# Routed experts: a 512-column unit for four slot tiles, scatter-adds straight into the output, and the last products released tile by tile

## The edit

An expert with four tiles does each chunk's gate and up matmuls in one unit of 512 columns, and ScalarE and VectorE work on 512 columns at once; one with five keeps two halves of 320. The semaphores count a wide unit as two. `sums` and the copy to `out` are gone: the residual is stored to `out`, the indirect DMAs add to `out` with a bounds check that drops rows from 2048 on, and no spare rows are filled. In the last chunk each tile's down matmuls release that tile's product by themselves.

```diff
             sp.dma_start(gate_sb[:, :, 0:EXPERTS], router.rearrange("(dc p) e -> p dc e", p=P)).then_inc(gate_landed, 16)
-            sp.dma_start(sums[0:B * C, :].rearrange("(t p) d -> p t d", p=P), residual[:, :, :]).then_inc(stored, 16)
-            sp.dma_start(sums[B * C:, :].rearrange("(t p) d -> p t d", p=P), residual[:, 0:SLOTS // P, :]).then_inc(stored, 16)
+            sp.dma_start(out.rearrange("b c t -> (b c) t").rearrange("(t p) d -> p t d", p=P), residual[:, :, :]).then_inc(stored, 16)
             for quarter in range(4):
                 tiles = slice(quarter * TILES // 4, (quarter + 1) * TILES // 4)
                 sp.wait_ge(ln.norm_done, tiles.stop)
                 sp.dma_start(xn_rows.rearrange("(t p) d -> p t d", p=P)[:, tiles, :], xn[:, tiles, :]).then_inc(stored, 16)
             for r in range(routing.RING):
                 sp.dma_start(routing.raw[:, r, :], weights[r, :, :]).then_inc(routing.raw_landed[r], 16)
-            sp.wait_ge(stored, 6 * 16)
+            sp.wait_ge(stored, 5 * 16)
             for r in range(routing.RING):
                 sp.wait_ge(routing.raw_landed[r], 16)
 
...
-        units = []
-        for m in range(CHUNKS):
-            for s in range(2):
-                units += [("gate", m, s), ("up", m, s)]
-                if 0 <= m - FIRST_TURN < ST:
-                    units += [("turn", m - FIRST_TURN, s)]
-        bank_of = {u: n % 3 for n, u in enumerate(units)}
-        assert len(units) % 3 == 0
         PAIRS, TURNS = 2 * CHUNKS, 2 * ST
+
+        class Plan:
+
+
+            def __init__(self, tiles):
+                self.tiles, self.parts = tiles, 1 if tiles * P <= T else 2
+                self.width, self.weight = tiles * P // self.parts, 2 // self.parts
+                self.units = []
+                for m in range(CHUNKS):
+                    for s in range(self.parts):
+                        self.units += [("gate", m, s), ("up", m, s)]
+                        for h in self.turns(m, s):
+                            self.units.append(("turn", m - FIRST_TURN, h))
+                self.bank_of = {u: n % 3 for n, u in enumerate(self.units)}
+
+            def turns(self, m, s):
+                if not 0 <= m - FIRST_TURN < ST:
+                    return ()
+                return (s,) if self.parts == 2 else (0, 1)
+
+            def cols(self, s):
+                return slice(s * self.width, (s + 1) * self.width)
...
                     for r in range(RING):
                         load(RING * i + r, r)
                 sp.wait_ge(added, 16 * ST * EXPERTS)
-                for part in range(4):
-                    rows = slice(part * B * C // 4, (part + 1) * B * C // 4)
-                    sp.dma_start(out.rearrange("b c t -> (b c) t")[rows, :], sums[rows, :]).then_inc(out_stored, 16)
-                sp.wait_ge(out_stored, 4 * 16)
-
         @block.gpsimd
...
                         pool.wait_ge(y_done, ST * e + j + 1)
-                        pool.indirect_dma_start(sums, bass.IndirectOffsetOnAxis(rows, 0), y[:, j, :], None, compute_op=ALU.add).then_inc(added, 16)
+                        pool.indirect_dma_start(out_rows, bass.IndirectOffsetOnAxis(rows, 0), y[:, j, :], None, bounds_check=B * C - 1, oob_is_err=False, compute_op=ALU.add).then_inc(added, 16)
 
...
-                def expert(e, tiles):
-                    half = tiles * P // 2
+                def expert(e, plan):
                     for m in range(CHUNKS):
                         c = CHUNKS * e + m
-                        for s in range(2):
-                            p = PAIRS * e + 2 * m + s
-                            act.wait_ge(gate_full, p + 1)
+                        for s in range(plan.parts):
+                            done, cols = plan.pairs(e, m, s), plan.cols(s)
+                            act.wait_ge(gate_full, done)
                             if not (is_first(e) and m == 0):
-                                act.wait_ge(mult_done, p - 1)
-                            act.activation(silu[:, s, 0:half], unit_ps[:, bank_of["gate", m, s], 0:half], ACT.Silu).then_inc(silu_done, 1)
-                            act.wait_ge(mult_done, p + 1)
+                                act.wait_ge(mult_done, done - 2)
+                            act.activation(silu[:, cols], unit_ps[:, plan.bank_of["gate", m, s], 0:plan.width], ACT.Silu).then_inc(silu_done, plan.weight)
+                            act.wait_ge(mult_done, done)
                             if not (is_first(e) and m < 2):
                                 act.wait_ge(down_done, c - 1)
-                            act.activation(inter_hi[:, m % 2, s * half:(s + 1) * half], inter[:, s, 0:half], ACT.Copy).then_inc(ihi_done, 1)
-                            if has_next(e) and ("turn", m - FIRST_TURN, s) in bank_of:
-                                turn_high(e + 1, m - FIRST_TURN, s, bank_of["turn", m - FIRST_TURN, s])
+                            act.activation(inter_hi[:, m % 2, cols], inter[:, cols], ACT.Copy).then_inc(ihi_done, plan.weight)
+                            if has_next(e):
+                                for h in plan.turns(m, s):
+                                    turn_high(e + 1, m - FIRST_TURN, h, plan.bank_of["turn", m - FIRST_TURN, h])
                             if s == 0 and (has_next(e) or m + AHEAD < CHUNKS):
                                 split(c + AHEAD, (m + AHEAD) % RING, CHUNKS // RING * e + (m + AHEAD) // RING)
...
-                def expert(e, tiles):
-                    half = tiles * P // 2
+                def expert(e, plan):
+                    tiles = plan.tiles
                     for m in range(CHUNKS):
                         c = CHUNKS * e + m
-                        for s in range(2):
-                            p = PAIRS * e + 2 * m + s
-                            dve.wait_ge(silu_done, p + 1)
-                            dve.wait_ge(up_full, p + 1)
+                        for s in range(plan.parts):
+                            done, cols = plan.pairs(e, m, s), plan.cols(s)
+                            dve.wait_ge(silu_done, done)
+                            dve.wait_ge(up_full, done)
                             if not (is_first(e) and m == 0):
-                                dve.wait_ge(ilo_done, p - 1)
-                            dve.tensor_tensor(inter[:, s, 0:half], silu[:, s, 0:half], unit_ps[:, bank_of["up", m, s], 0:half], ALU.mult).then_inc(mult_done, 1)
-                            dve.wait_ge(ihi_done, p + 1)
-                            cols = slice(s * half, (s + 1) * half)
-                            dve.tensor_tensor(inter_lo[:, m % 2, cols], inter[:, s, 0:half], inter_hi[:, m % 2, cols].bitcast(F32), ALU.subtract).then_inc(ilo_done, 1)
-                            if has_next(e) and ("turn", m - FIRST_TURN, s) in bank_of:
-                                turn_low(e + 1, m - FIRST_TURN, s, bank_of["turn", m - FIRST_TURN, s])
+                                dve.wait_ge(ilo_done, done - 2)
+                            dve.tensor_tensor(inter[:, cols], silu[:, cols], unit_ps[:, plan.bank_of["up", m, s], 0:plan.width], ALU.mult).then_inc(mult_done, plan.weight)
+                            dve.wait_ge(ihi_done, done)
+                            dve.tensor_tensor(inter_lo[:, m % 2, cols], inter[:, cols], inter_hi[:, m % 2, cols].bitcast(F32), ALU.subtract).then_inc(ilo_done, plan.weight)
+                            if has_next(e):
+                                for h in plan.turns(m, s):
+                                    turn_low(e + 1, m - FIRST_TURN, h, plan.bank_of["turn", m - FIRST_TURN, h])
                             if s == 0 and (has_next(e) or m + AHEAD < CHUNKS):
                                 split(c + AHEAD, (m + AHEAD) % RING)
                     dve.wait_ge(y_ready, 1)
-                    dve.wait_ge(down_done, CHUNKS * (e + 1))
                     if not is_first(e):
                         dve.wait_ge(added, 16 * ST * e)
                     for j in range(tiles):
+                        if j < tiles - 1:
+                            dve.wait_ge(tile_out, (ST - 1) * e + ST - tiles + 1 + j)
+                        else:
+                            dve.wait_ge(down_done, CHUNKS * (e + 1))
                         last = ST - j if j == tiles - 1 else 1
                         dve.tensor_scalar(y[:, j, :], out_ps[:, j, :], routing.slot_weight[:, bass.ds(e * ST + j, 1)], None, ALU.mult).then_inc(y_done, last)
...
                     for j, kind in enumerate(("gate", "up")):
-                        bank_free(e, (kind, m, s))
-                        bank = bank_of[kind, m, s]
+                        bank_free(e, plan, (kind, m, s))
+                        bank = plan.bank_of[kind, m, s]
                         for k, (w, x) in enumerate(((gu_hi, x_hi), (gu_lo, x_hi), (gu_hi, x_lo))):
                             for dc in range(TC):
```

(94 more changed lines are left out.)

## The computation

```python
def _L1_ffn_ref(x, gate_kernel, w0_kernel, w1_kernel, wo_kernel):   # 8 experts, 2 per token, MLP = 1024
    gate_logits = jnp.einsum('bsd,de->bse', x, gate_kernel)
    top_k_weights, top_k_indices = jax.lax.top_k(gate_logits, TOP_K)
    top_k_weights = jax.nn.softmax(top_k_weights, axis=-1)
    one_hot = jax.nn.one_hot(top_k_indices, NUM_EXPERTS, dtype=x.dtype)
    combine = jnp.einsum('bsk,bske->bse', top_k_weights, one_hot)
    h0 = jnp.einsum('bsd,edm->bsem', x, w0_kernel)
    h1 = jnp.einsum('bsd,edm->bsem', x, w1_kernel)
    inter = jax.nn.silu(h0) * h1
    return jnp.einsum('bse,bsem,emd->bsd', combine, inter, wo_kernel)
...
x = x + _L1_ffn_ref(_layernorm(x, axis=-1), ...)
```

## Baseline

| what | us |
|---|---|
| median of 3 runs | 2290.17 (2284.42 to 2291.09) |
| the profiled execution's own time | 2287.34 |
| its span in the profile | 2285.6 |
| TensorE busy with matmuls, of the span | 1945.9 (85%) |
| VectorE, ScalarE, GpSimd busy | 1289.3, 771.2, 463.1 |
| TensorE busy from 1980 to 2060 us, at full granted clock | 79.91 of 80 |
| TensorE busy from 2248 to 2286 us | 2.98 of 38 |

### One profiled run, no edit

How to read it: one execution, slowest core, us unless ns; L and a number is a source line. 1 busy time by engine, 2 the same in 40 slices (tenths; PEclk the granted TensorE clock), 3 DMA queues, 4 the chain that set the end, 5 groups by cost and what they waited for, 6 DMA issues and landing times. The chain is left out here.

```text
span 2285.6 us, 29789 instructions
## 1 busy us (share of the span) xinstructions
PE 1945.9 (85%) x10353; PEld 1463.0 (64%) x10354; DVE 1289.3 (56%) x1864; ACT 771.2 (34%) x1382; POOL 463.1 (20%) x388
## 2 busy tenths in 40 slices
PE   3788888888699999999887787854998989998993
PEld 2333333332578888888755555643898988998993
DVE  4777778774423233233389999995443334443441
ACT  2366666667312112121141111112332323332430
POOL 3212122200000000000076767611020120221011
PEclk7799999999799999999988999976999999999997
DMA  6332333230110101000023333233342342443323
GB/s 181 69 65 61 64 62 65 52 59 2 55 56 0 55 0 55 0 0 0 3 90 80 85 79 85 64 131 121 118 130 77 110 117 85 129 130 77 124 66 97
DMA packets 66470, 165.70 MB, mean 72 GB/s; under 512 B 13016, under 2 KB 19384, under 8 KB 66264
## 3 DMA queue, kind: packets, MB, share of 16 engines
q1 hardware_dynamic: 55784, 140.55, 21.8%
q0 software_dynamic: 8960, 20.98, 4.7%
q10 hardware_dynamic: 1584, 2.36, 0.5%
HBM read 117.70 MB, written 24.64 MB: 62 GB/s over the span
## 5 line engine op out<-in xcount | busy, mean ns | idle before, releaser
L445 DVE TENSOR_REDUCE a_maxima<-a_ring 128x2 f32<-128x1024 f32 x256 | 300.3, 1217 | 22.1 <-PE a_ring L587 22.0
L360 ACT ACTIVATE a_weights<-a_score_ps 128x512 f32<-128x512 f32 x468 | 254.0, 595 | 165.0 <-PE a_score_ps L615 156.5
L1339 PE MATMUL c_y<-c_kv_hi,c_toeplitz 128*128 128x512 f32 x576 | 212.8, 453 | 72.5 <-DVE c_kv_lo L1226 71.7
L957 DVE TENSOR_TENSOR f_inter<-f_silu,f_gu_ps 128x512 f32<-128x512 f32 x64 | 44.0, 687 | 320.5 <-ACT f_silu L876 320.5
L1874 PE MATMUL e_unit<-e_x_hi,e_gu_hi 128*128 (+1 forms) x1024 | 179.0, 298 | 29.6 <-issue 29.6
L1809 DVE TENSOR_TENSOR e_inter<-e_silu,e_unit 128x256 f32<-128x256 f32 (+1 forms) x128 | 57.0, 446 | 250.6 <-PE e_unit L1874 198.1
L1339 PEld LDWEIGHTS c_y<-c_kv_hi,c_toeplitz 128*128 128x128 f32 x576 | 117.7, 209 | 125.2 <-issue 88.2
L1874 PEld LDWEIGHTS e_unit<-e_x_hi,e_gu_hi 128*128 128x128 f32 x1024 | 158.0, 194 | 40.4 <-issue 31.9
L1874 PE MATMUL e_unit<-e_x_hi,e_gu_lo 128*128 (+1 forms) x1024 | 178.1, 297 | 0.0
L1874 PE MATMUL e_unit<-e_x_lo,e_gu_hi 128*128 (+1 forms) x1024 | 177.9, 297 | 0.0
L1730 POOL DMA_INDIRECT sums<-e_y,r_add_rows x40 | 63.8, 1596 | 550.7 <-DVE e_y L1823 542.1
(11 more groups left out here) (253 smaller groups left out, 3703.3 us busy)
## 6 DMA issues: line engine op xcount, KB each, us to landing
r_raw<-in_experts SPq DMA_DIRECT2D x64, 768.0 KB, 4.2
c_toeplitz<-k_split SPq DMA_DIRECT2D x32, 512.0 KB, 4.9
f_raw<-in_ffn SPq DMA_DIRECT2D x16, 768.0 KB, 6.8
c_x_rows<-in_ctx_rows SPq DMA_DIRECT2D x32, 256.0 KB, 2.6
a_ctx_raw<-in_ctx SPq DMA_DIRECT2D x8, 512.0 KB, 3.7
a_stack0q<-a_qk_hi SPq DMA_DIRECT2D x64, 64.0 KB, 2.3
a_stack1k<-a_qk_hi SPq DMA_DIRECT2D x64, 64.0 KB, 2.3
a_stack1q<-a_qk_hi SPq DMA_DIRECT2D x64, 64.0 KB, 2.3
```

Source lines behind the costliest of these rows:

```text
L360: act.activation(weights[:, step % 2, 2 * u + half, :], score_ps[:, (2 * pair + half) % BANKS, :], ACT.Exp, scale=SCALE).then_inc(exp_done, 1)
L445: dve.tensor_reduce(maxima[:, h // 8, :, h % 8 // 2, tc], unit_banks(("max", m, i)), AX.X, ALU.max).then_inc(taken, 1)
L1339: mm = pe.matmul(y_ps[:, par, lc, :], toeplitz[:, slot, part, cols], products[:, par, mc, :], start=(mc == k == 0), stop=(mc == lc and k = ...
```

## Measured

Run time went down by 2.4%.

The kernel after takes 2231.89 us (median of 4, 2231.53 to 2233.78), against 2287.3 us for the kernel before: a ratio of 0.9758, 95% interval 0.9739 to 0.9778.

The account below looks back on a forecast made before the run. TensorE was taken to bound the expert stage, with a serial tail behind. Savings of 10 + 15 + 2 + 1.5, near 29 us of 2290.2, gave 2261 us, range 2250 to 2272 in 8 of 10 cases.

Parts of the forecast that it names:

- the term for TensorE's idle at "issue" where experts meet: At changes of expert, TensorE waits 29.6 us in all; the smaller four-tile body may shift this a few us either way.
- Wider matmuls: Gate and up of four-tile experts: 5.50 instead of 5.74 us per chunk, over 40 chunks 10 us less.
- The longer chain of silu, product and splits: In four-tile experts' chunks, the longer chain should stay hidden behind a chunk of over 8 us.
- The copy: At the kernel's end, the wait for copying the sums to the output goes: 15 us less.
- the fifth, empty tile's add: Last expert's fifth scatter-add has only slots without a token; when dropped, nothing has to land: 1 to 2 us less.
- The closing 4 to 5 us stay: At the kernel's end, the closing 4 to 5 us remain once the wait for the copy is gone.
- The release by tile: In the tail, the first product starts after three of the last twelve down matmuls, moving all scatter-adds 2 us earlier.
- The strongest way to the other side: Bodies laid out anew in memory: seven expert changes each grow 6 us, 42 in all, ending at 2303 us; slower: 0.02.

## Afterwards

### Why the prediction was wrong: the waits for code at the changes of expert

**The main cause of the size.** The change brought 55.4 us where 29 were forecast, mainly because TensorE's waits for its own code where experts meet shrank with it, by 18.0 us. The step that failed is the term for TensorE's idle at "issue" where experts meet: the forecast saw 29.6 us of it, said that a smaller body "may shift this by a few us either way", and put 0 into the sum. It fell to 11.9 us. Without the wait before the first gate matmul that is 18.0 us less, and 4 us of slower matmuls behind the gaps (an estimate, by subtraction) went with it. These 22 us are most of the miss of 26. Of the rest, 4.4 us came from the matmuls' pace and 3.6 from before the stage, and 3.4 went the other way at the end.

**What these waits are.** TensorE's branch to the head of the loop over experts took 4.4 us in the median before and 0.2 after, and its instruction queue moved 79 packets before and 57 after; two of the 79 start inside the branch of 4.69 us at 1765.38. With the four-tile experts put back to two halves of 256 columns the kernel took 2277.8 us and the branch 4.5 us again. So these waits went with the wide unit, which also halves the gate and up instructions of a four-tile body and so moves all code behind the first expert's body forward. That fewer instructions run is not enough for it: with 192 matmuls that never run placed behind the four-tile body of the first expert, so that nothing changes for the loop but where it lies, the kernel took 2249.9 us, the branch waited 4.6 to 4.9 us after every five-tile expert, and the instruction queue moved 68 packets. With such a piece in the loop alone it took 2237.9 us and those waits stayed away; with one behind all three four-tile bodies 2271.5 us. That the position of the code decides whether the loop's head must be fetched again is shown. By what rule the chip keeps or drops code is not: no run settles it. So that this change moved the code to a good place is luck, and not a property of wide units.

The Trainium skill, "Runtime: NRT & Kernel Launch", section "Instruction fetch mechanics", says that a taken branch whose target is not held must wait until its page is fetched by DMA, in blocks of 16 KiB. The trace agrees: 1.29 MB in 79 packets are 16.3 KB each, and the long branches of the two kernels take 3.4 to 5.2 us. The same section gives TensorE's store as 128 KiB, and further on calls the store two cache lines, 32 KiB, with purely sequential prefetch. In the kernel after, a branch back to the loop's head took 0.25 us (at 1759.36), and the five-tile pass behind it, 1,092 TensorE instructions in the trace from 1761 to 1846, ran with only the packet on the instruction queue that started at 1760.0. Two lines do not fit that, and the measurement decides.

**Wider matmuls: right in kind, 10 us forecast, 14.4 measured.** 24 matmuls of gate and up were to fall from 5.74 to 5.50 us a chunk, by the pace of down matmuls; they take 5.44. The down matmuls behind them fell from 2.78 to 2.72 us too, by 0.06 us; they now stand in one run of twelve and not in two of six, and whether that is the reason no run shows. A chunk takes 8.16 instead of 8.52 us.

**The longer chain of silu, product and splits hidden: right.** No gap stands between chunks of the last expert, and the short wait of 0.18 us before its last down matmuls is gone as well.

**The copy: the wait was worth the 15 us forecast, but 13.1 came back.** The copy held the last barrier 14.9 us after the adds had landed. Behind it GpSimd's drain had ended unseen; without the copy the barrier waits 3.3 us for that drain. With the fifth, empty tile's add landing 1.5 us earlier, as forecast (4.0 us after its issue instead of 5.5), copy and empty add together gave 13.1 us instead of 16.5. With the scratch sums and the copy put back the kernel took 13.9 us more. The forecast's "The closing 4 to 5 us stay" had room for nothing else behind the copy; this term is the second step that failed, by 3.3 us.

**The release by tile: right.** 2 us forecast, and 2.25 in the traces: the first scatter-add starts 0.07 us after the last down matmul's start instead of 2.32. Undone alone it moved the time by 0.4 us, less than the runs differ among themselves.

**The strongest way to the other side** was a new layout of the two bodies that lengthens each change of expert by 6 us. The mechanism was the right one to fear and the sign was left to chance: the layout fell well here. The 3.6 us before the stage can't be laid to the change, as six kernels that share this part start the stage anywhere from 1601 to 1608 us.

### What to carry to other kernels

An idle term with the releaser "issue" at the changes of a loop's pass deserves its own look: read the duration of the engine's branches, and count it as a term that any edit to the code's length may add or remove. Code that never runs is a cheap probe for this: 192 unrun matmuls behind the first expert's body moved this kernel by 18 us. Whether it can serve as a lever is not shown: one wait of 3.6 us went with it, but no kernel here became faster by it. When a long last transfer goes, look at what ended under its cover, on every engine that the last barrier waits for.

### What the runs showed of the hardware that was not expected

The position of TensorE's code alone, with the same work, moved one loop's branch after five-tile experts from 0.2 to 4.7 us and the kernel from 2231.9 to 2249.9 us. Only TensorE's branches waited so: VectorE's and ScalarE's at the same place took 0.04 to 0.07 us in both kernels. GpSimd's drain ended 5.7 us after its last indirect DMA instruction (2219.3 to 2225.0), 3.3 us after that DMA's data had landed.
